# Destination tiles of 128 nodes, a new order of each engine's turn and contiguous weights in a two-layer graph kernel

### Which function is being tuned?

```python
# layer one: rows of a node's edges, grouped by src
seg_sum = jax.ops.segment_sum(edge_attr, row, num_segments=N)
seg_max = jax.ops.segment_max(edge_attr, row, num_segments=N)
seg_mean = seg_sum / jnp.maximum(cnt, 1.0)
h = jnp.concatenate([seg_sum, seg_max, seg_mean, u[batch]], axis=1)
x = x + jax.nn.relu(h @ W1 + b1) @ W2 + b2        # W1 [97, 128], W2 [128, 64]
# layer two
h = jnp.maximum(_layernorm(x, axis=-1), 0.0)
agg = jax.ops.segment_sum(h[src], dst, num_segments=N)
x = x + jax.nn.relu(agg @ W.T + b)                # W [64, 64]
```

### Which lines change?

Stage two has tiles of 128 nodes, as stage one: eight windows of 112 rows of one record in place of four of 224, one-hots of 112x1024 in place of 112x2048, 24 expansion matmuls a block in place of 48. Its node rows lie 64 floats apart in DRAM for one partition and tile, so a load or store of 1,024 nodes is made of rows of 256 bytes in place of 512. The tables of tile starts for destinations have 800 entries and 12 spans in place of 400 and 7. The one-hot ring goes from 2 to 4 tiles, that of records from 3 to 4. Expansions of stage two take three PSUM banks in turn, and so do the results of its matmul with W. The order of the calls in the loops of VectorE, ScalarE and TensorE changes, edges are scaled and transposed one block earlier, and the additions and stores lag further behind. The hidden tile of stage one is written transposed inside, so that layer two reads its weights contiguous and not with a stride of four floats.

```diff
 PAIRS = BLOCKS // 2
 STEP = 1024
-UNIT = (128, 256)
-PER = (8, 4)
+UNIT = 128
+PER = 8
 WP = 112
-WROWS = (WP, 2 * WP)
 CONST = (125, 122)
 AHEAD = 2
 REC = 98
 KEY = 96
-GROUPS = (800, 400)
-SPAN = (12, 7)
-LAST = (BLOCKS * PER[0], BLOCKS * PER[1])
-PAD = GROUPS[0] * UNIT[0]
+GROUPS = 800
+SPAN = 12
+LAST = BLOCKS * PER
+PAD = GROUPS * UNIT
 DUMMY = STEP
 ROWS = BLOCKS * STEP + DUMMY
...
 
 XRING = 8
-RRING = 3
+HRING = 4
+RRING = 4
 WRING = 4
 ORING = 3
 
-SRC_REC, SRC_WIN, SRC_HOT, SRC_EXP, SRC_ADD, SRC_PUT = 2, 5, 7, 8, 9, 10
-DST_REC, DST_WIN, DST_HOT, DST_EXP, DST_ADD, DST_PUT = 3, 6, 8, 9, 10, 11
-assert BLOCKS % 2 == 0 and N <= BLOCKS * STEP and PAD == GROUPS[1] * UNIT[1] and PAD % STEP == 0
+SRC_REC, SRC_WIN, SRC_HOT, SRC_EXP, SRC_ADD, SRC_PUT = 2, 5, 7, 8, 9, 11
+DST_TAKE, DST_CONV, DST_UP, DST_REC, DST_WIN, DST_HOT, DST_EXP, DST_ADD, DST_PUT = 2, 3, 4, 5, 9, 11, 12, 13, 15
+assert BLOCKS % 2 == 0 and N <= BLOCKS * STEP and PAD % STEP == 0
 assert HALF_E < 2 ** LOW and LOW_TOP < 255 * 256 and PAD + HIGH_ADD < 2 ** 17
 assert BT * REC <= DUMMY // P * D
...
         p_t = ps("p_t", [P, COLS])
         p_u = ps("p_u", [P, COLS])
-        p_e = [p_t, p_u]
-        p_s = [(p_t, p_u), (p_m[1],)]
+        p_e = [[p_t, p_u], [p_t, p_u, p_z[1]]]
+        p_d = [p_m, [p_m[0], p_m[1], p_z[0]]]
+        p_s = [(p_t, p_u), p_m]
 
         s_w = sem("weights_loaded")
...
 
         def win_count(k):
-            return sum(16 * PER[0 if j < BLOCKS else 1] for j in range(k % WRING, k + 1, WRING))
+            return 16 * PER * (k // WRING + 1)
 
         def delta(k):
-            return p_m[k % 2][:, 0:BT * D].rearrange("p (t d) -> p t d", d=D)
+            side, n = divmod(k, BLOCKS)
+            return p_d[side][n % len(p_d[side])][:, 0:BT * D].rearrange("p (t d) -> p t d", d=D)
 
         high_half = [t[:, :, :].rearrange("p t d -> p (t d)").bitcast(BF16).rearrange("p (t d w) -> p t d w", t=BT, w=2)[:, :, :, 1] for t in rest]
...
             if side == 0:
                 return at.rearrange("(b p t) d -> p b (t d)", b=2, p=P)
-            return at.rearrange("(q p t) d -> p q (t d)", p=P, t=2)
+            return at.rearrange("(s p) d -> p s d", p=P)
 
         def looped_rows(table, m):
...
             if side == 0:
                 return tile[:, :, :]
-            return tile[:, :, :].rearrange("p b (q r) -> p (b q) r", q=4)
+            return tile[:, :, :].rearrange("p b (s d) -> p (b s) d", d=D)
 
         left = N - (BLOCKS - 1) * STEP - 512
...
                 if g >= WRING:
                     sp.wait_ge(expanded, g - WRING + 1)
-                for q in range(PER[side]):
-                    if side == 0:
-                        sp.dma_start(win[g % WRING][0:WP, q, :], recs[side][bass.ds(at[q], WP), :]).then_inc(win_in[g % WRING], 16)
-                    else:
-                        sp.dma_start(win[g % WRING][0:WP, 2 * q:2 * q + 2, :],
-                                     recs[side][bass.ds(at[q], 2 * WP), :].rearrange("(p a) r -> p a r", a=2)).then_inc(win_in[g % WRING], 16)
+                for q in range(PER):
+                    sp.dma_start(win[g % WRING][0:WP, q, :], recs[side][bass.ds(at[q], WP), :]).then_inc(win_in[g % WRING], 16)
 
             def load_dense(side, k, table):
...
                 if n >= 2:
                     act.wait_ge(m_ok, n - 1)
-                s.activation(hid[n % 2][:, :], p_z[n % 2][:, :], ACT.Relu, bias=bias_z[:, :]).then_inc(hid_ok, 1)
+                s.activation(hid[n % 2][:, :].rearrange("p (t n) -> p n t", n=P), p_z[n % 2][:, :].rearrange("p (n t) -> p n t", t=BT),
+                             ACT.Relu, bias=bias_z[:, :]).then_inc(hid_ok, 1)
 
             def upper(k):
...
             scale_attr(0)
             act.wait_ge(s_bound, 2)
-            count_below(nodef, 0)
+            count_below(nodef)
+            scale_attr(1)
             for n in range(BLOCKS + SRC_REC):
                 if valid(n - 1):
                     hidden(n - 1)
+                if valid(n + 2):
+                    scale_attr(n + 2)
                 if valid(n - SRC_REC):
                     middle(0, n - SRC_REC)
-                if valid(n + 1):
-                    scale_attr(n + 1)
                 if valid(n - 1):
                     upper(n - 1)
...
                     if valid(n - 1):
                         normalize(n - 1)
+                    if valid(n):
+                        deviation(n)
+                    if valid(n - DST_TAKE):
+                        take_turned(n - DST_TAKE)
+                    if valid(n - DST_UP):
+                        upper(BLOCKS + n - DST_UP)
                     if valid(n - DST_REC):
                         middle(1, n - DST_REC)
-                    if valid(n - 2):
-                        upper(BLOCKS + n - 2)
-                    if valid(n - 1):
-                        take_turned(n - 1)
-                    if valid(n):
-                        deviation(n)
                     if valid(n - DST_REC):
                         store_rec(1, n - DST_REC)
...
                 k = BLOCKS * side + m
                 dve.wait_ge(win_in[k % WRING], win_count(k))
-                base = base_f[side][0:WP, PER[side] * m:PER[side] * (m + 1)]
-                if side == 0:
-                    v.tensor_tensor(rel[k % 2][0:WP, :, :], win[k % WRING][0:WP, :, KEY].unsqueeze(2).to_broadcast([WP, 8, 2]),
-                                    base.unsqueeze(2).to_broadcast([WP, 8, 2]), ALU.subtract).then_inc(rel_ok, 1)
-                else:
-                    v.tensor_tensor(rel[k % 2][0:WP, :, :].rearrange("p (q a) i -> p q a i", a=2),
-                                    win[k % WRING][0:WP, :, KEY].rearrange("p (q a) -> p q a", a=2).unsqueeze(3).to_broadcast([WP, 4, 2, 2]),
-                                    base.unsqueeze(2).unsqueeze(3).to_broadcast([WP, 4, 2, 2]), ALU.subtract).then_inc(rel_ok, 1)
+                v.tensor_tensor(rel[k % 2][0:WP, :, :], win[k % WRING][0:WP, :, KEY].unsqueeze(2).to_broadcast([WP, 8, 2]),
+                                base_f[0:WP, PER * m:PER * (m + 1)].unsqueeze(2).to_broadcast([WP, 8, 2]), ALU.subtract).then_inc(rel_ok, 1)
 
             def onehots(side, m):
                 k = BLOCKS * side + m
-                if m >= 2:
-                    dve.wait_ge(expanded, k - 1)
+                if m >= HRING:
+                    dve.wait_ge(expanded, k - HRING + 1)
                 dve.wait_ge(rel_ok, k + 1)
-                half = UNIT[side] // 2
-                v.tensor_tensor(oneh[side][m % 2][0:WP, :, :].rearrange("p s (n i) -> p s n i", i=2),
-                                node_of[side][0:WP, :].rearrange("p (n i) -> p n i", i=2).unsqueeze(1).to_broadcast([WP, 8, half, 2]),
+                half = UNIT // 2
+                v.tensor_tensor(oneh[side][m % HRING][0:WP, :, :].rearrange("p s (n i) -> p s n i", i=2),
+                                node_of[0:WP, :].rearrange("p (n i) -> p n i", i=2).unsqueeze(1).to_broadcast([WP, 8, half, 2]),
                                 rel[k % 2][0:WP, :, :].unsqueeze(2).to_broadcast([WP, 8, half, 2]),
                                 ALU.is_equal).then_inc(hot_ok, 1)
...
                     if pair_ >= ORING:
                         dve.wait_ge(d_out[side][pair_ % ORING], 16 * (pair_ // ORING))
+                to = p_e[side][m % len(p_e[side])]
                 if side == 0:
-                    ins = v.tensor_tensor(dout[pair_ % ORING][:, b_, :], p_e[k % 2][:, :], din[pair_ % 2][:, b_, :], ALU.add)
+                    ins = v.tensor_tensor(dout[pair_ % ORING][:, b_, :], to[:, :], din[pair_ % 2][:, b_, :], ALU.add)
                 else:
-                    ins = v.scalar_tensor_tensor(dout[pair_ % ORING][:, b_, :], p_e[k % 2][:, :], 0.0, din[pair_ % 2][:, b_, :], ALU.max, ALU.add)
+                    ins = v.scalar_tensor_tensor(dout[pair_ % ORING][:, b_, :], to[:, :], 0.0, din[pair_ % 2][:, b_, :], ALU.max, ALU.add)
                 ins.then_inc(added, 1)
 
             for n in range(BLOCKS + SRC_ADD):
+                if valid(n):
+                    scans(n)
                 if valid(n - SRC_ADD):
                     add_dense(0, n - SRC_ADD)
                 if valid(n - SRC_HOT):
                     relative(0, n - SRC_HOT)
                 if valid(n - SRC_REC):
                     remainder(n - SRC_REC)
-                if valid(n):
-                    scans(n)
                 if valid(n - SRC_REC):
                     lower(n - SRC_REC)
...
 
                 for n in range(BLOCKS + DST_ADD):
-                    if valid(n - DST_ADD):
-                        add_dense(1, n - DST_ADD)
+                    if valid(n):
+                        moments(n)
                     if valid(n - DST_HOT):
                         relative(1, n - DST_HOT)
                     if valid(n - DST_REC):
                         remainder(BLOCKS + n - DST_REC)
                     if valid(n):
-                        moments(n)
```

(104 more changed lines are left out.)

19 lines of the change are left out of this document (9 added, 10 removed).

### What did one profiled run look like?

One profiled execution on the slowest core, in us unless ns is written; L12 is line 12 of the kernel. 1 busy time (PEld: TensorE's weight loads), 2 busy tenths in 40 slices (PEclk: granted clock), 3 DMA queues, 4 the chain that ended last, 5 costly groups with the idle time before them and its releaser, 6 DMA issues.

```text
span 1488.8 us, 30367 instructions
## 1 busy us (share of the span) xinstructions
PE 950.7 (64%) x9237; PEld 738.6 (50%) x9237; DVE 1040.4 (70%) x2703; ACT 514.5 (35%) x1708; POOL 826.4 (56%) x837
## 2 busy tenths in 40 slices
PE   0021102799999999999999972356655565465665
PEld 0010001466766766666676651255555565455565
DVE  8988884667776777777777752366667666676665
ACT  0020002333333333333333321544454445455451
POOL 6200003777765666666566103777777777777760
PEclk9995555657555676555556655577778868877777
DMA  1000001268777887777787764378888888888787
GB/s 46 0 0 0 0 21 48 53 169 219 211 214 216 220 215 216 217 211 214 205 222 212 212 192 114 101 209 218 221 226 221 223 218 221 226 224 225 209 231 223
DMA packets 342667, 254.79 MB, mean 171 GB/s; under 512 B 129196, under 2 KB 305168, under 8 KB 342502
## 3 DMA queue, kind: packets, MB, share of 16 engines
q1 hardware_dynamic: 289190, 194.16, 47.7%
q0 software_dynamic: 25088, 19.32, 7.7%
q10 hardware_dynamic: 28224, 39.35, 7.3%
HBM read 159.97 MB, written 92.69 MB: 170 GB/s over the span
## 4 chain that ended last, share of the span: by engine, by line
POOL 28%; SPq 25%; issue 15%; PE 10%; DVE 2%; DMA 2%; ACT 1%; POOLq 0%; DVEq 0%; ACTq 0%
POOL xa L579 28%; SPq L399 16%; PE p_z L1316 3%; SPq L383 3%; PE p_m L1324 3%; SPq L390 3%; SPq L416 1%; PE p_g L1309 1%; SPq L412 1%; PE p_t L1335 1%; DVE feats L1052 1%; PE p_u L1335 1%; ACT sign_out L628 1%; DMA din<-node_table 1%; PE p_m L1322 0%
## 5 line engine op out<-in xcount | busy, mean ns | idle before, releaser
L567 POOL DMA_INDIRECT xa<-in_edge_attr_dram,gi x392 | 381.9, 974 | 397.9 <-DVE rn L977 199.9
L579 POOL DMA_INDIRECT xa<-node_table,gi x392 | 413.3, 1054 | 208.5 <-issue 119.2
L1369 PE MATMUL p_g<-ident,hn 128*128 128x128 f32 x196 | 56.7, 384 | 237.1 <-ACT hn L703 236.8
L1324 PE MATMUL p_m<-w_s,hid 128*128 128x64 f32 x784 | 207.1, 430 | 0.0
L1316 PE MATMUL p_z<-feats,w_s 96*128 96x512 f32 x196 | 191.7, 1080 | 20.5 <-DVE feats L1052 20.2
L1324 PEld LDWEIGHTS p_m<-w_s,hid 128*128 128x128 f32 x784 | 190.4, 328 | 18.1 <-issue 13.6
L1083 DVE TENSOR_TENSOR oneh<-node_of,rel 112x1024 bf16<-112x1024 bf16 (+1 forms) x196 | 186.4, 951 | 1.0
L703 ACT ACTIVATE hn<-xa,nmr,rstd 128x64 f32<-128x64 f32 x392 | 140.5, 429 | 123.5 <-DVE nmr L1146 122.1
L1050 DVE TENSOR_TENSOR_SCAN feats<-c_rows,feats,p_g 64x512 f32<-64x512 f32 x97 | 123.0, 1268 | 76.4 <-PE p_g L1309 76.4
L1132 DVE BATCH_NORM_STATS2 stat<-xa 128x6 f32<-128x64 f32 x392 | 59.1, 213 | 156.9 <-DMA xa<-node_table,gi 156.7
L658 ACT ACTIVATE hid<-p_z,bias_z 128x512 f32<-128x512 f32 x98 | 67.3, 687 | 248.9 <-PE p_z L1316 248.9
(11 more groups left out here) (247 smaller groups left out, 1414.2 us busy)
## 6 DMA issues: line engine op xcount, KB each, us to landing
records<-rec ACTq DMA_DIRECT2D x196, 196.0 KB
win<-records SPq DMA_DIRECT2D x784, 42.9 KB
win<-records SPq DMA_DIRECT2D x392, 85.8 KB
node_table<-dout SPq DMA_DIRECT2D x49, 512.0 KB, 3.7
din<-node_table SPq DMA_DIRECT2D x49, 512.0 KB
out_dram<-dout SPq DMA_DIRECT2D x49, 512.0 KB
din<-in_x_dram SPq DMA_DIRECT2D x48, 512.0 KB
c_rows<-rows_src SPq DMA_DIRECT2D x147, 128.0 KB
```

Of the source, the lines that this page charges most:

```text
L567: g.indirect_dma_start(out=xa[n % XRING][:, t, 0:FE], out_offset=None, in_=edge_attr, in_offset=bass.IndirectOffsetOnAxis(ap=gi[0][:, BT * ...
L579: g.indirect_dma_start(out=xa[k % XRING][:, t, :], out_offset=None, in_=T, in_offset=bass.IndirectOffsetOnAxis(ap=gi[1][:, BT * n + t:BT * ...
L1324: last = mm(p_m[n % 2][:, D * t:D * (t + 1)], hid[n % 2][:, t::BT], w2_s[:, :], start=False, stop=t == BT - 1)
```

### How long did it take before?

| what | before |
|---|---|
| median of 3 runs (lowest to highest) | 1484.29 us (1482.97 to 1490.74) |
| profiled execution, its span | 1490.61 us, 1488.8 us |
| busy: PE, VectorE, ScalarE, GpSimd | 64%, 70%, 35%, 56% |
| 350 to 780 us (430 us, stage one): PE, VectorE, GpSimd busy; DMA share; granted clock | 413.06, 316.32, 272.28 us; 0.79; 0.61 |
| 940 to 1488 us (548 us, stage two): PE, VectorE, GpSimd busy; DMA share; granted clock | 317.60, 360.27, 394.06 us; 0.80; 0.76 |
| one gather issue on GpSimd, mean: stage one, stage two | 974 ns, 1054 ns |
| one-hot on VectorE, mean of one: 112x1024 in 400 to 700 us, 112x2048 in 1000 to 1400 us | 683 ns, 1218 ns |

### What did the forecast say?

The prediction took TensorE to bound stage one and GpSimd stage two, whose DMA queues would bind after the change. It summed -69 + 30 + 6 = -33 us to 1,452 us, between 1,395 and 1,515.

### Faster or slower?

New time over old: 1.1128, so slower.

The changed kernel takes 1654.24 us (median of 9 runs, 1648.69 to 1660.57) against 1485.73 us (median of 10 runs) of the kernel before: a ratio of 1.1128, with a 95% interval of 1.1097 to 1.1159. It is 11% slower.

What follows compares the result with a forecast made beforehand.

Steps and rivals of the forecast that it cites:

- The step that stage one is bound by TensorE: Stage one: TensorE busy 413 of 430 us; contiguous weights and new order save 0.7 us a block, 69 us over 98.
- the price of the stride: Layer two of stage one: some 130 ns of each 257 ns matmul is the stream, the rest weights read with a stride.
- the 0.5 to 1 us a block foreseen: Stage one, layer two: what contiguous weights should give back on TensorE in each block.
- The step that stage two adds packets: Stage two: 1,230 us more packet time, 19% of 16 engines; share 0.8 to about 1.0, some 30 us longer.
- The step that halving one-hots and expansions saves little directly: Stage two: GpSimd's four gathers bind at 5.5 us a block, so halving one-hots (1,218 ns) and expansions saves little directly.
- The step that the start gets some 6 us longer: Head, before the stages: about 6 us more, estimated from twelve comparisons in 4.26 us.
- The other way that it named: Both stages: small packets cost stage two 105 us, stage one gives only 50: about 1,545 us; chance of slower 0.27.

### Why was the prediction wrong?

The prediction added -69 us in stage one, 30 in stage two and 6 ahead of the stages to -33 us. Measured were 6, 147 and 6, and 11 between the stages, which the sum has no term for: 170 us between the two profiled executions, 168 between the medians.

The main cause of the 168 us: in the changed kernel SyncE issues eight window loads a block in stage two and not four, and its queue became what the stage waits for. With four a block again, and all the rest as changed (the one-hots then miss part of the records, but matmuls, one-hots and bytes loaded are the same), the kernel took 1501.0 us and not 1654.2. Each issue costs SyncE 0.50 us, so four more are 2.0 us a block; before, SyncE had waited 147 of 400 us there, about 2 us of each block of 5.5, and this slack was used up. What came on top then counted in full: the load and the store of two blocks, now 2,048 rows of 256 bytes each and not 1,024 of 512, held SyncE up for another 0.8 us a block. With rows of 512 bytes alone the kernel took 1578.5 us, and with load and store in different turns of SyncE alone 1584.0 us, so each takes most of that hold away. In the kernel before, the small rows alone cost 0.6% (1493.6 us), as there the slack takes them.

Point by point:

- The step that stage one is bound by TensorE, so that contiguous weights and the new order give 69 us: this step failed. TensorE did gain: its busy time between 350 and 780 us fell from 413 to 330 us. But the stage got 6 us longer. VectorE now stood idle for 138 us before the scans of 38 blocks, until their coefficient rows came, whose loads SyncE had issued too late. With these loads issued by ScalarE the stage became 30 us shorter (the kernel 1623.9 us), though TensorE's work was the same, so SyncE's queue holds the changed stage one. It had no wait in the kernel before either (its view of waits has no row between 350 and 780 us), and the page before had SyncE's queue with 25% of the chain, 16% on the window issues of stage one alone. That it held the stage there as well is argued from this; no run took issues off it in the kernel before, and none had the contiguous weights without the new order. A PE that is 96% busy by a modelled end was taken for the limit, without the queue that feeds it.
- Within that step, the rows read for the price of the stride (eight matmuls in 2.06 us, about half of it the strided weights) were taken at the lower clock. There contiguous weights took 1.97 us, 0.09 less; the gain came at the higher clock, 1.11 us and not 2.08. That TensorE's saving in all was near the 0.5 to 1 us a block foreseen (0.73 us a block of busy time in layer two's matmuls, 207.1 and 135.1 us over 98 blocks) is in part luck.
- The step that stage two adds packets, and the DMA engines price them at 30 us: the price was near, the step from there to the time failed. A share that goes from 0.8 to about 1.0 of a block of 5.5 us, or 5.5 us of packet time, was foreseen, and 0.77 of 6.9 us, or 5.3, measured. But the extra windows were counted as packets and not as issues of one engine, one after another. And the engines' mean share was taken for the limit, where the queue alternates between a phase in which the engines are full (110% for the queue) and one in which SyncE is the limit (42.5%), so that it ends at 0.77 and not at 1. With the dense transfers issued by ScalarE the same packets took 1544.0 us at a share of 0.94.
- The step that halving one-hots and expansions saves little directly, as GpSimd's gathers bind: the binding was right, but the gathers' issue itself depends on the one-hots, and this term was put at nearly nothing. An issue that met a one-hot on VectorE took 1,226 ns before, one that met none 944. With windows and rows as before the mean issue went from 1,054 to 976 ns, and the gathers of stage two took 500.9 us and not 530.8. The kernel then took 1492.7 us, 0.4% over before: the 30 us are lost again ahead of stage one, in it, between the stages and at the end.
- The step that the start gets some 6 us longer: right in size, 6.3 us. The comparisons of tile starts, which it was estimated from, are 2.4 us of it (twelve in 4.13 us where seven smaller ones took 1.72); the 24 matmuls that sum them, in place of 7, took 3.3 us longer. So the close number is partly luck.
- The other way that it named, small packets at their full price and only 50 us from stage one, about 1,545 us, was the right side but again priced by packets. That load and store stand back to back, as their lags are both odd (11 and 15, where they were 8 and 11), is in the diff and was not in the sum.

The Trainium skill says, on the page "DMA: Bandwidth & Descriptors" in the section "Issuing engines are not separate DMA queues", that issuing from several engines only saves the sequencer's time, "which is usually small relative to the DMA itself". Here it is not small: 16 windows of 43 KB hold SyncE for some 8 us of the 13.7 us of two blocks, and moving two issues in eighteen to another engine took 110 us off.

### What carries over to other kernels?

Count the issues of each queue, not only its bytes and packets: a DMA engine that is busy for four fifths of the time can be half idle in one phase and full in the next, when one engine issues everything in order. Look for the engine that never waits; an empty list of waits for a queue is a sign that it is full, and that work saved elsewhere may not show; a run that moves some issues to another engine tells. Where large transfers of many small rows share a queue with small ones, place them apart in the turns, and read from the lags whether two of them meet. Where an operand's stride is priced from a trace, take the rows at both levels of TensorE's clock.

### What did the runs show of the hardware that was not expected?

- The cost of the rows depends on what stands beside them: 76 us when eight windows fill the queue, and 8 us (1501.0 against 1492.7) with four, though the store is then held 2.23 us each time.
- A DMA issue that takes 0.32 to 0.47 us by itself took up to 3.1 us behind two transfers of 2,048 rows, and SyncE's next instruction started only after it.
- Weights read with a stride of four floats took 2.06 to 2.08 us for eight matmuls at either level of the clock; contiguous they took 1.11 us at the higher one and 1.97 at the lower. At the lower clock the stride cost little, so the change gave TensorE most where its clock was granted in full (mean 0.70 between 350 and 780 us, 0.61 before).
- ScalarE pays for writing the hidden tile transposed, 1,152 ns and not 687 for 128x512; it had the time, as TensorE's matmuls waited no longer for it (8.0 us over the run, 8.5 before).
- A gather's issue on GpSimd took 944 ns when VectorE made no one-hot meanwhile, and 1,226 ns on average, up to 2,017, when it made one of 112x2048.
